# Adaptive FFN with mixture of experts on one core: the residual c goes to token rows by VectorE block transposes and transfers within SBUF

**Profile.** How to read it: one execution, slowest core, us unless ns; L and a number is a source line. 1 busy time by engine, 2 the same in 40 slices (tenths; PEclk the granted TensorE clock), 3 DMA queues, 4 the chain that set the end, 5 groups by cost and what they waited for, 6 DMA issues and landing times.

```text
span 432.5 us, 6496 instructions
## 1 busy us (share of the span) xinstructions
PE 426.4 (99%) x2008; PEld 354.4 (82%) x2008; DVE 358.8 (83%) x614; ACT 296.9 (69%) x530; POOL 11.6 (3%) x22
## 2 busy tenths in 40 slices
PE   7999999999999999999999999999999999999997
PEld 4888888888888888888888787888888888889897
DVE  4977889989998999879889888989899885668963
ACT  5556777676878777777777978688787866574350
POOL 3700000000000000000000000000000000000000
PEclk8999999999999999999999999999999999999999
DMA  7510761202211121112112021621211000014202
GB/s 248 155 49 24 146 195 48 75 26 57 66 50 48 49 75 43 54 50 66 34 49 74 30 60 58 124 86 49 73 39 36 3 0 0 2 48 87 75 0 99
DMA packets 43361, 27.57 MB, mean 64 GB/s; under 512 B 19808, under 2 KB 42592, under 8 KB 43328
## 3 DMA queue, kind: packets, MB, share of 16 engines
q1 hardware_dynamic: 42528, 26.36, 21.7%
q0 software_dynamic: 512, 0.66, 0.6%
q10 hardware_dynamic: 288, 0.14, 0.1%
HBM read 25.05 MB, written 2.10 MB: 63 GB/s over the span
## 4 chain that ended last, share of the span: by engine, by line
PE 96%; DMA 1%; ACT 1%; SPq 0%; issue 0%; DVE 0%; ACTq 0%
PE turn L1082 64%; PE acc L1082 31%; DMA xo<-in_x_dram 1%; PE acc L1225 1%; ACT L518 1%; PE acc L1267 0%; ACT turn L582 0%; ACT h_hi L573 0%; SPq L332 0%; SPq L338 0%; DVE xo L1027 0%; ACT rexp L515 0%; PE acc L1182 0%; PE turn L1182 0%; ACT nav L511 0%
## 5 line engine op out<-in xcount | busy, mean ns | idle before, releaser
L1082 PE MATMUL turn<-xT_hi,w_lo 128*128 128x512 f32 (+1 forms) x372 | 142.7, 384 | 0.2 <-ACT turn L582 0.2
L1082 PE MATMUL turn<-xT_lo,w_hi 128*128 128x512 f32 (+1 forms) x372 | 141.9, 381 | 0.0
L1082 PE MATMUL turn<-xT_hi,w_hi 128*128 128x512 f32 (+1 forms) x372 | 141.6, 381 | 0.0
L573 ACT ACTIVATE h_hi<-h 128x512 fp32r<-128x512 f32 x96 | 60.3, 628 | 44.7 <-DVE h L790 44.6
L800 DVE TENSOR_TENSOR h_lo<-h,h_hi 128x512 fp32r<-128x512 f32 x96 | 67.5, 704 | 19.2 <-ACT h_hi L573 17.4
L1082 PEld LDWEIGHTS turn<-xT_hi,w_lo 128*128 128x128 f32 x372 | 70.3, 189 | 15.0 <-ACT turn L582 1.4
L1082 PEld LDWEIGHTS turn<-xT_hi,w_hi 128*128 128x128 f32 x372 | 70.2, 189 | 13.5
L1082 PEld LDWEIGHTS turn<-xT_lo,w_hi 128*128 128x128 f32 x372 | 70.3, 189 | 12.9
L1082 PE MATMUL acc<-h_hi,w_lo 128*128 128x512 f32 x192 | 75.0, 390 | 0.0
L1082 PE MATMUL acc<-h_hi,w_hi 128*128 128x512 f32 x192 | 74.7, 389 | 0.0
L1082 PE MATMUL acc<-h_lo,w_hi 128*128 128x512 f32 x192 | 74.7, 389 | 0.0
(11 more groups left out here) (146 smaller groups left out, 458.5 us busy)
## 6 DMA issues: line engine op xcount, KB each, us to landing
w_raw<-n_L_cond_skill_gate_dram SPq DMA_DIRECT2D x16, 256.0 KB, 3.0
w_raw<-in_L_cond_skill_up_dram SPq DMA_DIRECT2D x16, 256.0 KB, 2.9
w_raw<-n_L_cond_skill_down_dram SPq DMA_DIRECT2D x16, 256.0 KB, 2.8
xo<-in_x_dram SPq DMA_DIRECT2D x4, 512.0 KB, 5.5
w_raw<-_L_cond_shared_gate_dram SPq DMA_DIRECT2D x8, 256.0 KB, 3.4
w_raw<-in_L_cond_shared_up_dram SPq DMA_DIRECT2D x8, 256.0 KB, 3.1
w_raw<-_L_cond_shared_down_dram SPq DMA_DIRECT2D x8, 256.0 KB, 2.8
out_dram<-xo SPq DMA_DIRECT2D x7, 256.0 KB, 2.1
```

The lines of the kernel that those rows point to most:

```text
L573: sc.activation(h_hi[:, m % RING, :], h32[:, m % 2, :], ACT.Copy).then_inc(h_hi_done, 1)
L1082: ins = pe.matmul(o, l, r, start=start and i == 0, stop=stop and i == len(passes) - 1, skip_group_check=True)
```

**Old kernel.**

| | us |
|---|---|
| median of 3 runs | 436.67 |
| lowest, highest | 434.1, 436.83 |
| the profiled execution: its time | 434.44 |
| its span | 432.5 |
| TensorE matmul busy (PE) | 426.4 (99%) |
| VectorE busy (DVE) | 358.8 (83%) |
| ScalarE busy (ACT) | 296.9 (69%) |

**Computes.**

```python
# cond: top-2 of 8 experts, weights from cond_8, plus a shared expert
c   = sum_e w[b,e] * (gelu_tanh(x @ gate_e) * (x @ up_e)) @ down_e + (gelu_tanh(x @ gs) * (x @ us)) @ ds
# ffn: one expert chosen from the last token of c
sel = argmax(softmax(gelu(c[:, -1] @ Wp1 + bp1) @ Wp2 + bp2))
h   = gelu(c @ W1[sel] + b1[sel])                    # 256 -> 512
out = x + c + 0.3 * ((h @ W2[sel] + b2[sel]) @ Wo + bo)
```

**Change tried.** c with its bias is written by ScalarE to a place apart (`c_apart`), in token-tile order. VectorE transposes it in 32x32 blocks back into `c_all` (`flip_c`, 4 of 128x512 for each batch). SyncE then moves the blocks between partitions by 16 transfers for each half of a batch (32 in a batch, 128-byte runs), and `add_moe` reads the rows from SBUF. `turn_c` is gone. b1 has a place for each batch and its load waits for nothing; b2 is loaded ahead of W2. The load of batch 1's W1 now waits until c of batch 0 is added.

```diff
+        def c_apart(b, t):
+            if b == 0:
+                return f_raw[:, t * KH * HALF:(t + 1) * KH * HALF]
+            if t:
+                return w_raw[:, :, :, :].rearrange("p s a n -> p (s a n)")[:, 2 * KH * HALF:3 * KH * HALF]
+            return w_sum[:, :, :].rearrange("p a n -> p (a n)")
+        def c_rows(b, t):
+            return c_apart(b, t).rearrange("p (i h) -> p i h", h=H)
+        def c_blocks(b, t):
+            return c_all(b)[:, t, :, :].rearrange("p k n -> p (k n)")
...
             # load_expert(b), SyncE
                 if b:
                     for n in range(2):
                         sp.wait_ge(f_split[n], KH * b)
+                    sp.wait_ge(c_added, 4 * b)
...
                 if b:
-                    sp.wait_ge(inner_gelu, 2 * FT * b)
-                sp.dma_start(b1_c[:, :], ...)
+                    sp.wait_ge(b2o_done, KH * b)
+                sp.dma_start(b2_row[:, :], ...)
+                sp.dma_start(b1_c[:, b, :], ...)
                 # 8 loads of W2
-                if b:
-                    sp.wait_ge(b2o_done, KH * b)
-                sp.dma_start(b2_row[:, :], ...)
+            def store_rows(b, t):
+                sp.wait_ge(c_flipped, KH * (2 * b + 2 - t))
+                for g in range(GROUPS):
+                    blocks = c_blocks(b, t)[g * QB:(g + 1) * QB, :].rearrange("j (a q n) -> j q a n", q=GROUPS, n=QB)
+                    for q in range(GROUPS):
+                        rows = c_apart(b, t)[q * QB:(q + 1) * QB, :].rearrange("j (a g n) -> j g a n", g=GROUPS, n=QB)
+                        sp.dma_start(rows[:, g], blocks[:, q]).then_inc(c_rows_loaded[t], 16)
...
+            store_rows(0, 1)
+            store_rows(0, 0)
             load_expert(1)
+            store_rows(1, 1)
+            store_rows(1, 0)
             # then the output transfers
...
             # bias_c, ScalarE
                 for k in range(KH):
-                    sc.activation(c_all(b)[:, t, k, :], c_all(b)[:, t, k, :], ACT.Identity,
+                    sc.activation(apart[:, k], c_all(b)[:, t, k, :].rearrange("p (i n) -> p i n", n=P), ACT.Identity,
                                   bias=c_bias[:, k:k + 1]).then_inc(c_biased, 1)
...             # ScalarE, end of batch 0's part of the tail (was in batch 1's)
+                    bias_c(1, 1)
                     bias_c(1, 0)
...
             # VectorE, pairs of batch 1: choice, Wo, W2, bias, splits one pair earlier, then
+                if 20 <= k < 24:
+                    flip_c(0, (23 - k) // 2, k % 2)
+            def flip_c(b, t, k):
+                ve.wait_ge(c_biased, KH * (2 * b + 2 - t))
+                cols = slice(k * HALF, (k + 1) * HALF)
+                ve.transpose(c_blocks(b, t)[:, cols], c_apart(b, t)[:, cols]).then_inc(c_flipped, 1)
             # VectorE, tail: add_moe(0, 0) after take_moe(1, 0), add_moe(0, 1) after router_choice(1)
-                add_moe(b, 0)
-                if b == 0:
+                if b:
+                    add_moe(1, 0)
+                else:
                     rest_moe(1, 1, 0)
                     rest_moe(1, 1, 1)
                 add_out(0)
                 if b == 0:
                     rest_f(1, 0)
                     rest_f(1, 1)
                     turn_w2(1, 0)
                     turn_w2(1, 1)
-                add_out(1)
-                add_moe(b, 1)
-                if b == 0:
                     rest_moe(1, 0, 0)
                     rest_moe(1, 0, 1)
                     bias(1, 0)
                     bias(1, 1)
+                add_out(1)
+                if b:
+                    add_moe(1, 1)
+                else:
+                    rest_f(1, 2)
+                    rest_f(1, 3)
+                    flip_c(1, 1, 0)
+                    flip_c(1, 1, 1)
                 add_out(2)
                 if b == 0:
-                    rest_f(1, 2)
-                    rest_f(1, 3)
+                    flip_c(1, 0, 0)
+                    flip_c(1, 0, 1)
                 add_out(3)
...
             # TensorE
             def fold(b):
                 if b:
-                    pe.wait_ge(c_added, 4 * b)
+                    pe.wait_ge(fold_split, 2 * b)
...
-                turn_c(b, 0)
                 for q in (2, 3):
                     final(b, 0, q)
-                turn_c(b, 1)
                 for q in (0, 1):
                     final(b, 1, q)
```

More of the change, by code:

```diff
@@ L134, in adaln_moe_ffn @@
         bp2_r = sb("bp2_r", [1, E])
-        b1_c = sb("b1_c", [P, FT])
+        b1_c = sb("b1_c", [P, B, FT])
         logit = sb("logit", [P, B, E])
@@ L256, in adaln_moe_ffn @@
         c_split = sem("c_split")
-        c_turned = sem("c_turned")
+        c_flipped = sem("c_flipped")
+        c_rows_loaded = [sem(f"c_rows_loaded{t}") for t in range(2)]
         c_added = sem("c_added")
@@ L300, in adaln_moe_ffn @@
         EXPERT_BEHIND = chunk_no(1, 1, 3)
+        ROWS = 16 * GROUPS * GROUPS
         NAV, LOGITS = SWITCH + 6, SWITCH + 7
@@ L354, in load_expert @@
                 if b:
-                    sp.wait_ge(inner_gelu, 2 * FT * b)
-                sp.dma_start(b1_c[:, :], b1[k, :].rearrange("(f p) -> p f", p=P)).then_inc(fb_loaded, 16)
+                    sp.wait_ge(b2o_done, KH * b)
+                sp.dma_start(b2_row[:, :], b2[k, :].partition_broadcast(P)).then_inc(b2_loaded, 16)
+                sp.dma_start(b1_c[:, b, :], b1[k, :].rearrange("(f p) -> p f", p=P)).then_inc(fb_loaded, 16)
                 for m in range(KH):
@@ L361, in load_expert @@
                                      in_blocks(W2[k, :, :], m, g)).then_inc(f_loaded[1], 16)
-                if b:
-                    sp.wait_ge(b2o_done, KH * b)
-                sp.dma_start(b2_row[:, :], b2[k, :].partition_broadcast(P)).then_inc(b2_loaded, 16)
+            def store_rows(b, t):
[5 more added lines that the diff above has]
+                        sp.dma_start(rows[:, g], blocks[:, q]).then_inc(c_rows_loaded[t], 16)
             load_x(0, 1)
@@ L504, in bias_c @@
                 sc.wait_ge(c_split, KH * (2 * b + 2 - t))
+                if b == 0 and t:
+                    sc.wait_ge(w2_turned, KH)
+                elif b == 0:
+                    sc.wait_ge(f_split[0], KH)
+                apart = c_apart(b, t).rearrange("p (i k n) -> p k i n", k=KH, n=P)
                 for k in range(KH):
-                    sc.activation(c_all(b)[:, t, k, :], c_all(b)[:, t, k, :], ACT.Identity,
+                    sc.activation(apart[:, k], c_all(b)[:, t, k, :].rearrange("p (i n) -> p i n", n=P), ACT.Identity,
                                   bias=c_bias[:, k:k + 1]).then_inc(c_biased, 1)
@@ L644, in inner @@
                         sc.wait_ge(h_split, len(h_no) - 3 + f)
-                    sc.activation(inner_act[f], turn[:, INNER_BANKS[f], :], ACT.Gelu, bias=b1_c[:, f:f + 1]
+                    sc.activation(inner_act[f], turn[:, INNER_BANKS[f], :], ACT.Gelu, bias=b1_c[:, b, f:f + 1]
                                   ).then_inc(inner_gelu, 1)
@@ L667, in _ @@
                                   acc[:, 0, i, :].rearrange("p (f h) -> p f h", h=H), ACT.Copy).then_inc(fold_hi_done, 1)
-                if b:
-                    bias_c(1, 1)
                 inner(1, 2)
@@ L680, in _ @@
                     round_f(1, 3)
-                else:
+                    bias_c(1, 1)
                     bias_c(1, 0)
@@ L821, in beside @@
                     rest_moe(0, (7 - k) // 2, k % 2)
+                if k == 9:
+                    router_choice(0)
                 if k == 10:
-                    router_choice(0)
-                if k == 11:
                     turn_wo()
[L826 to L831, removed]
+                if k in (12, 13):
+                    turn_w2(0, k - 12)
+                if k in (14, 15):
+                    bias(0, k - 14)
+                if 16 <= k < 20:
+                    rest_f(0, k - 16)
+                if 20 <= k < 24:
+                    flip_c(0, (23 - k) // 2, k % 2)
             def pair(b, j, i, before):
@@ L891, in add_moe @@
                     ve.wait_ge(x_loaded[1 - u], 16 * b + 16)
-                    ve.wait_ge(c_turned, 4 * b + 2 * u + i + 1)
-                    ve.tensor_tensor(xo[:, b, 2 * q:2 * q + 2, :],
-                                     acc[:, 1 - u, i, :].rearrange("p (t h) -> p t h", h=H),
+                    ve.wait_ge(c_rows_loaded[1 - u], ROWS * (b + 1))
+                    ve.tensor_tensor(xo[:, b, 2 * q:2 * q + 2, :], c_rows(b, 1 - u)[:, 2 * i:2 * i + 2, :],
                                      xo[:, b, 2 * q:2 * q + 2, :], ALU.add).then_inc(c_added, 1)
@@ L1038, in _ @@
                     take_moe(1, 0)
+                    add_moe(0, 0)
                 inner(0, 2)
@@ L1043, in _ @@
                     router_choice(1)
+                    add_moe(0, 1)
                 inner(1, 0)
@@ L1210, in inner @@
                         True, True).then_inc(inner_done, 1)
[L1212 to L1228, removed]
```

**After the run.** Change in run time: -0.34%.

The median went from 436.25 us (434.1 to 437.08, 16 executions) to 434.26 us (433.23 to 436.49, 16 executions); the ratio is 0.9966, with a 95% interval of 0.9950 to 0.9982. So the gain is between nothing and 2 us, where TensorE was relieved of 3.5 us. Between the two comparisons the changed kernel hardly moved, and the kernel before fell by 1.9 us (10 of its 16 executions took over 436 us in the first, 4 of 20 in the second); no trace shows why.

The account below looks back on a forecast made before the run. TensorE was taken to bound the kernel, its matmuls without a gap from 350 us: 3.5 us removed less 0.5 us lost gives 3.0 us, with 0.5 us more at risk. Forecast 433.3 us, between 430.6 and 436.8.

Parts of the forecast that it names:

- TensorE gives up 3.5 us: On TensorE's path from 350 us to the last result: taking out four turn_c of 0.87 us each removes 3.5 us.
- At the hand-over between the batches: Inner of batch 1, second tile: needs the bank the third add_out frees near 402.7 us; TensorE loses about 0.5 us.
- W2 lands near 395 us: Batch 1's W2 load: its issues follow at once instead of waiting for b1, landing near 395 instead of 397.5 us.
- The row transfers of batch 1: 32 issues at 0.35 to 0.6 us take 11 to 19 us, ending by 413 to 421, before last adds near 423.
- The outputs of batch 0 queue behind the rows: Outputs of batch 0 queue behind batch 1's row transfers; no size was given.
- The way to the other side: Strongest slower case: batch 1's row transfers take about 1.1 us each, hold SyncE past 430 us, delaying outputs and last adds: 440 us.

**Why the prediction was right in its direction and too high in its gain.**

The main cause of the small gain: the 32 row transfers of batch 1 kept SyncE's queue busy for 22.2 us, to 426.4 us, and the last add of c (by 3.67 us) and all outputs waited behind them. With the last 16 of them issued by GpSimd and nothing else changed, the kernel took 430.8 us, 3.25 us less than the changed kernel and 0.9911 of the kernel before.

- **TensorE gives up 3.5 us, four times 0.87 us.** Right. Counted from the start of the tail, and with what was lost at the hand-over, the last matmul came 3.0 us earlier in the profile after, and 3.3 us in a second profile of the same kernel.
- **At the hand-over between the batches the third add_out ends near 402.7 us, and TensorE loses 0.5 us.** Right in mechanism and about in size: it ended at 404.7 us in an execution that ran 2.2 us late. The prediction's own two figures, asked for at 402.4 us and free at 402.7 us, give 0.3 us, and its sum took 0.5 us. The loss before `inner`'s second tile of batch 1 was about 0.4 us in the profile after (404.24 to 404.83 us between two matmuls' starts, where 0.23 us is usual), 0.05 to 0.6 us in the other profiles.
- **W2 lands near 395 us, since nothing holds its issue any more.** Right: the block transposes of W2 began at 397.54 us, which is 395.4 us without the late start.
- **The row transfers of batch 1 take 0.35 to 0.6 us each, start near 402 us and end by 413 to 421 us, ahead of the last adds.** This step failed. They started at 404.2 us (402.0 us without the late start, as forecast), took 0.65 to 0.73 us each and ended at 426.4 us (424.2 us without it). The last rows landed at 427.7 us, and VectorE had been ready to add them since 424.1 us; the 1.9 us from issue to landing was not reckoned with either. The trace before already had the price: W2's eight issues started from 390.9 to 395.4 us, which is 4.5 / 7 = 0.64 us from one to the next. The lower end of the prediction's range is the length of one issue instruction (0.35 us), not the distance between starts. 32 times 0.65 us is 21 us, and from 404 us that ends at 425 us.
- **The outputs of batch 0 queue behind the rows.** Seen, but given no price. All 2 MB of output then left in one piece, and the last transfers took 3.2 to 3.4 us instead of 1.7 us. With batch 0's four outputs moved to GpSimd and the row transfers left on SyncE, the kernel took 432.74 us, 1.3 us less.
- **The way to the other side: 1.1 us per transfer, outputs past 430 us, 440 us.** The mechanism came, in a milder form. It took nearly all of the gain, not more.

The size of the gain was wrong: 3.0 us were reckoned for the tail, and the two profiles of the changed kernel show 0.1 us gained and 0.4 us lost there. That the forecast of 433.3 us is only 1.0 us below the measured 434.26 us owes something to luck. The sum itself gives 433.7 us from the 436.67 us that the kernel before had then; the forecast stands 0.4 us lower without a term for it. And the kernel before took 434.38 us when both were timed again, against 434.05 us for the changed kernel: no gain that can be told from none.

The page "Perfetto Trace Analysis" of the Trainium skill (section What "DMA-bound" means) lists as one kind of limit the sequencer of the issuing engine, seen as a track solid with DMA slices. The trace agrees: SyncE's queue is solid from 404.2 to 431.6 us while the DMA engines were busy for 28% of the time up to 426.4 us. The same section of the Trainium skill says that large descriptors are what matters there; here the measurement decides otherwise, since with half of the runs in each row transfer an issue took 601 ns instead of 611 ns, and outputs of 256 KB were issued every 0.66 us just the same. The section DMA Optimizations of that page of the Trainium skill says that balancing transfers over the engines that can issue them may help where descriptor generation is the bottleneck; with GpSimd as the second issuer the 3.25 us came back.

**What to carry to other kernels.**

When work moves from a busy engine to many small transfers, price the issuing queue: number of transfers times the distance between the starts of back-to-back issues in the trace (not the length of one), added to the moment the data is ready, and set against the moment it is needed, with the time from issue to landing (1.9 us here) on top. Then look at what stands behind them in the same queue; outputs held back to the end leave in one piece and slow each other. If an idle engine can issue half of the transfers, the data path may well take both. Fewer and larger transfers would be the other remedy; it was not tried here.

**What the runs showed of the hardware.**

- SyncE's issues back to back came every 0.64 to 0.66 us for 16 KB, 32 KB and 256 KB alike (16 row transfers of either size in 10.3 to 10.4 us, eight outputs in 5.25 us); with idle time between, an output's issue took 0.35 to 0.42 us. The first 16 row transfers of batch 1 took more, 0.71 to 0.78 us each on average, with single issues of 1.1 to 1.9 us; why is not shown.
- GpSimd's 16 issues of the same row transfers took 9.84 us, 0.62 us each, beside SyncE's 12.1 us, and the rows landed in 2.3 us instead of 1.9 us. Idle GpSimd was as good an issuer as SyncE here. Its 16 transfers count as 512 packets, the same 16 from SyncE as 4352.
- Two profiles of the same kernel differ by 2.7 us at the start of the tail (382.38 and 379.71 us): the first transpositions began 1.3 us later in the one, and its mean granted TensorE clock over the first 40 us was 0.91 of full against 1.00. That is as large as the effect in question, so two single profiles have to be compared from a common point inside the kernel.
